# Four layers on one core: a bias table loaded from two queues, expert weights fetched two groups ahead, and a ninth tap spread over the accumulation

## The chip, the core and the metric

The kernel runs on one core of a Trainium2 chip. The metric is device time in microseconds (us) for one launch that computes all four layers. In the text PE is the matmul engine (TensorE), PEld its weight loads, DVE is VectorE, ACT is ScalarE, POOL is GpSimd, and SP is SyncE, which here only issues DMA transfers. A DMA transfer can be issued by SP, ACT or POOL; each has a queue of its own.

## The reference

The input is a map of 4 x 128 x 128 tokens with 128 channels, all fp32. Two layers follow each other, each of a convolution with attention and a mixture of experts, both with a residual:

```python
# layer 0
x = x + L0_conv(_ln_c(x), w_qkv, w_v, w_proj)
t = to_tokens(x); x = from_tokens(t + L0_ffn(_ln_t(t), gate_w, gate_b, weight1, weight2))
# layer 1
x = x + L1_conv(_ln_c(x), q_w, kv_w, pos_table, proj_w, proj_b)
t = to_tokens(x); x = from_tokens(t + L1_ffn(_ln_t(t), gate_w, gate_b, weight1, weight2))

# L0_conv, K2 = 9 taps, 4 heads of 32
att = softmax((x @ w_qkv.T).reshape(..., 4, 9, 9) * scale)     # per token, head: 9 x 9
v   = einsum('pij,bnpj->bnpi', w_v, patches_3x3(x))            # one 128x128 matrix per tap
out = einsum('bhnpq,bhnqd->bhnpd', att, v)                     # mix the taps
y   = overlap_add_3x3(out); return y @ w_proj.T

# ffn, 64 experts, each picks its 8 best tokens of a batch
probs = softmax(x @ gate_w.T + gate_b, axis=tokens); topv, topi = top_k(probs, 8)
pooled = einsum('bked,bke->bed', x[topi], topv)
h = gelu([pooled, 1] @ weight1[e]); o = [h, 1] @ weight2[e]    # 128 -> 512 -> 128 per expert
outputs[topi] += o * topv

# L1_conv: blocks of 8x8 tokens attend to a window of 14x14, 8 heads of 16,
# with a bias that is gathered from pos_table by relative place
attn = softmax(q @ k.T * scale + pos_table[rel]);  return (attn @ v) @ proj_w.T + proj_b
```

## The kernel before

The program is four phases, one after the other, with a barrier of all engines between them: `conv0_phase`, `ffn_phase` ("f0"), `conv1_phase`, `ffn_phase` ("f1"). Names in the profile carry the phase's letter: c for both convolutions, f for both expert phases. The order of each engine's work is written out by hand; engines wait for one another on semaphores, and an engine that waits holds everything behind it in its own program.

**conv0.** The map is cut into 68 steps of 8 rows (a loop of 17 rounds over 4 ring slots, so each engine's loop body holds four steps). In one step PE makes the attention logits of 8 rows (`logits(r)`, L510, two PSUM banks in turn), 18 "fills" of values (`fill(f)`, L528: four taps of eight tiles, in two PSUM banks `v_ps`), mixes taps with the attention (`accumulate(k, i)`), turns the next rows (`turn_x(g)`, L569, one bank) and projects (`project(g)`, L577). ACT copies every fill out of PSUM into `V` (L440). DVE takes the softmax of the logits and spreads the attention into band matrices (`make_band`, L225). The map of taps is awkward: eight of the nine taps fill the 128 partitions of a matmul four at a time, and the ninth is left over. So `accumulate(k, i)` for i = 0 to 3 runs 16 matmuls with 128 active rows and 32 columns (L550), and behind i = 3 stands a tail of 32 matmuls with 32 active rows and 32 columns for the ninth tap (L558), which read `V8` and `band8`.
**ffn.** A scan of 68 slots computes gate logits and per-chunk best tokens; then the 64 experts run in 8 groups of 8. Group g needs 2 MB of `w1`, 2 MB of `w2` and a small bias. They have two buffers, but SP issues the load of group g only behind `sp.wait_ge(pre_ready, g * 2)` and `sp.wait_ge(out_summed, g * 2)`, that is after group g - 1 is finished (L786 to L790). The load of group 0 is issued after the scan. In a group PE does the first product (L1079), ACT the gelu, PE turns (L1088) and does the second product (L1095), DVE keeps the result (L968).

**conv1.** Before its main loop the phase loads five weight tiles (L1270), then a bias table: 128 transfers, one for each partition, all issued by SP (`load_bias`, L1267). The first rows (`load(t)`, L1277) follow on the same queue. DVE waits for the whole table, makes three versions of it (L1409 to L1415), and only then takes the statistics of the first rows; PE and ACT then make the first two strips (L1628 to L1631, ACT's copies L1530), and the scores start (L1605).

Of the kernel before, what the change touches and what calls it, by code (L numbers as in the profile page):

```python
# [76 lines left out]
def conv0_phase(nc, xp, wqkvT, wvT, wprojT, x1):  # L77
# [7 lines left out]
    with ExitStack() as ctx:  # L85
# [4 lines left out]
        wraw = sb("wraw", [128, NPH * K2])  # L90
# [12 lines left out]
        xout = [sb(f"xout{i}", [128, SROWS, C]) for i in range(2)]  # L103
# [15 lines left out]
        V8 = sb("V8", [128, QTILES, C])  # L119
        band = [sb(f"band{i}", [128, QTILES, 2, HEADS0, BAND]) for i in range(2)]  # L120
        band8 = sb("band8", [128, QTILES, HEADS0, BAND])
# [3 lines left out]
        v_ps = ph.banks("v", 2)  # L125
        logit_ps = ph.banks("logit", 2)
        turn_ps, = ph.banks("turn", 1)
# [40 lines left out]
        FILLS = [(0, 0), (0, 1), (0, 2), (0, 3), (1, 0), (1, 4), (1, 1), (1, 5), (1, 2), (1, 3),  # L168
                 (2, 0), (2, 1), (2, 2), (2, 3), (3, 0), (3, 1), (3, 2), (3, 3)]
        NF = len(FILLS)  # L170
        DVE_CHAIN = 20
# [8 lines left out]
        def _(sp):  # L180
            sp.dma_start(wraw[:], wqkvT).then_inc(weights_in, 16)
# [5 lines left out]
            zeros = band8[:].rearrange("p j h l -> p (j h l)")[:, 0:rest * C].rearrange("p (r c) -> p r c", c=C)  # L187
# [3 lines left out]
            with sp.Fori(0, STEPS0 // RING, 1) as turn:  # L191
                for slot in range(RING):
# [5 lines left out]
                    sp.dma_start(xin[old][:], xp_rows[:, bass.ds(s * SROWS + (XP_IN + SROWS), SROWS), :]).then_inc(xin_loaded[old], 16)  # L198

                    sp.wait_ge(band_d, s * 8)  # L200
                    sp.wait_ge(band8_ready, s)
                    sp.dma_start(xres[u][:], xp_rows[:, bass.ds(s * SROWS + XP_RES, SROWS), :]).then_inc(xres_loaded[u], 16)
# [6 lines left out]
                    for k in range(QUARTERS):  # L209
                        js = slice(QTILES * k, QTILES * k + QTILES)  # L210
                        for q in range(4):
# [3 lines left out]
                        sp.dma_start(A8[old][32 * k:32 * k + 32],  # L215
                                     att_hbm[old][js, :, :, 8 * NPH:9 * NPH].rearrange("j g r x -> (g r) j x")).then_inc(A8_loaded[old], 16)
                    sp.wait_ge(z_added, s * 2 + 2)
                    sp.dma_start(x1_rows[:, bass.ds(s * SROWS + XP_RES, SROWS), :], xout[u][:]).then_inc(x1_stored[u], 16)
# [44 lines left out]
        def _(dve):  # L263
            for buf in (*xT[0], *xT[1], *xT[2], *xT[3], A[0], A8[0], V[1], V8, Y[0], Y[1], mask, band[1], acc_ps[1], band8):
                last = dve.memset(buf[:], 0.0)
# [13 lines left out]
            raw = wraw[:].rearrange("c (p h q) -> c q h p", p=K2, h=HEADS0)  # L279
# [7 lines left out]
            with dve.Fori(0, STEPS0 // RING, 1) as turn:  # L287
                for slot in range(RING):
# [45 lines left out]
                    def add_z(g):  # L334

                        dve.wait_ge(z_made, s * 2 + g + 1)
                        if g == 0:
                            dve.wait_ge(xres_loaded[u], (it + 1) * 16)
                            dve.wait_ge(x1_stored[u], it * 16)
                        rows = slice(4 * g, 4 * g + 4)  # L340
                        dve.tensor_tensor(xout[u][:, rows].rearrange("t r c -> t (r c)"), xres[u][:, rows].rearrange("t r c -> t (r c)"),  # L341
                                          z_ps[:], ALU.add).then_inc(z_added, 1)
# [36 lines left out]
                    def ninth_bands():  # L379

                        dve.wait_ge(A8_loaded[u], (it + u) * 64)
                        dve.wait_ge(acc_made, s * 4 + 1)
                        make_band(dve, band8[:].rearrange("p j h l -> p (j h) l"), A8[u][:].rearrange("p j x -> p (j x)"),
# [10 lines left out]
                    logit_row(3)  # L394
                    bands(0, 1)
# [3 lines left out]
                    ninth_bands()  # L399
# [20 lines left out]
        def _(act):  # L420
            act.wait_ge(consts_d, 2)
            act.sem_inc(v_kept, 2)
            act.sem_inc(xT_kept, 2)
            with act.Fori(0, STEPS0 // RING, 1) as turn:
                for slot in range(RING):
# [3 lines left out]
                    def keep_fill(f):  # L429

                        k, i = FILLS[f]
                        act.wait_ge(v_made, s * NF + f + 1)
                        if i < 4:
                            act.wait_ge(acc_made, s * 4 + k)
                            half_q, g = divmod(i, 2)
                            dst = V[k % 2][:, g, 4 * half_q:4 * half_q + 4, :]
                        else:
                            act.wait_ge(acc_made, s * 4 + 1)
                            dst = V8[:, 4 * (i - 4):4 * (i - 4) + 4, :]
                        act.activation(dst.rearrange("p j c -> p (j c)"), v_ps[f % 2][:], ACT.Copy).then_inc(v_kept, 1)  # L440
# [166 lines left out]
EG = 8  # L607
# [1150 lines left out]
```

## Time and profile before

| | us |
|---|---|
| median of the runs (3; 8684.43 to 8705.65) | 8691.21 |
| profiled execution, its own time | 8738.99 |
| span of that execution | 8735.5 |
| PE / PEld busy | 6911.3 / 5085.5 |
| DVE / ACT / POOL busy | 6222.5 / 4953.5 / 2851.8 |

The profile is of one execution, 0.5% longer than the median of the others. The page shows each engine's busy time over the span, and the span in 40 slices; the queries used below are the stretches of each phase, the instructions of one engine in order of time, the waits of one stretch, and the chain of work that ended last. A matmul's own duration is modelled and overlaps that of its neighbours, so starts are compared with starts. An idle time in brackets is the time that an engine stood still just before an instruction, and behind the arrow is what ended it; "issue" there means that no other engine's work did.

### The profile page before, as it was taken

The page shows a single profiled execution, that of the slowest core. Times are in us where ns is not written, and L with a number is a line of the kernel's source. Part 1 is how long each engine was busy: PE and PEld are TensorE (multiplying, and loading weights), DVE is VectorE, ACT ScalarE, POOL GpSimd, SP SyncE. Part 2 cuts the span into 40 slices and gives each one's busy share as a digit, 9 for nine tenths or more (in the row PEclk, how much of TensorE's full clock was granted, in tenths as well). Part 3 has the DMA queues.
Part 4 walks back from the last instruction along what each step waited for, and adds up shares of the span by engine and source line. Part 5 has one row for each costly group of instructions (what it writes and reads, how often), then busy time and mean ns, then how long its engine had stood idle before and what let it go on. Part 6 is the DMA issues. An engine that isn't in the chain of part 4 may idle for free. (4 is left out here: it accounts for less than half of the span.)

```text
span 8735.5 us, 363007 instructions
## 1 busy us (share of the span) xinstructions
PE 6911.3 (79%) x139406; PEld 5085.5 (58%) x139406; DVE 6222.5 (71%) x21391; ACT 4953.5 (57%) x15639; POOL 2851.8 (33%) x2702
## 2 busy tenths in 40 slices
PE   6888888888888886634399999999999999996634
PEld 5667666677677674313266666666666666663313
DVE  8788888888888887862366666666666666667852
ACT  3444444444444445620287878788787878886620
POOL 0000000000000002321266666666666666664321
PEclk9999999999999996555699999999999999996555
DMA  3333333333333333333011111111111111112332
GB/s 80 91 90 90 94 89 93 89 93 90 93 88 94 87 96 84 91 90 103 19 31 31 31 31 31 27 29 31 31 31 31 30 27 30 31 31 65 92 91 96
DMA packets 1061892, 562.27 MB, mean 64 GB/s; under 512 B 454208, under 2 KB 1007236, under 8 KB 1060160
## 3 DMA queue, kind: packets, MB, share of 16 engines
q1 hardware_dynamic: 1056064, 534.48, 23.6%
q8 instruction: 1151, 18.86, 0.9%
q0 software_dynamic: 4096, 4.17, 0.2%
q14 instruction: 581, 4.76, 0.2%
HBM read 374.78 MB, written 162.59 MB: 62 GB/s over the span
## 5 line engine op out<-in xcount | busy, mean ns | idle before, releaser
L1370 POOL TENSOR_TENSOR c_prob<-c_prob,c_inv 128x784 f32<-128x784 f32 x1030 | 1539.4, 1495 | 1381.8 <-DVE c_inv L1483 1381.8
L1567 ACT ACTIVATE c_prob<-c_score,c_low 128x196 f32<-128x196 f32 x4124 | 1828.6, 454 | 2.2 <-DVE c_low L1429 2.2
L440 ACT ACTIVATE c_V<-c_v_ps 128x512 f32<-128x512 f32 x1224 | 734.5, 600 | 1562.1 <-PE c_v_ps L528 1560.7
L528 PE MATMUL c_v_ps<-c_wv,c_xT 128*32 128x128 f32 x39168 | 1435.5, 284 | 154.2 <-issue 153.3
L528 PEld LDWEIGHTS c_v_ps<-c_wv,c_xT 128*32 128x32 f32 x39168 | 1170.3, 114 | 408.7 <-issue 281.1
L225 DVE TENSOR_TENSOR c_band<-c_A,c_mask 128x2016 f32<-128x2016 f32 x612 | 1365.2, 2249 | 2.3 <-DMA c_A<-att_hbm 2.0
L1617 PE MATMUL c_probT_ps<-c_ident,c_prob 128*112 128x128 f32 (+1 forms) x8224 | 1147.1, 284 | 0.0
L1617 PEld LDWEIGHTS c_probT_ps<-c_ident,c_prob 128*112 128x112 f32 (+1 forms) x8224 | 874.6, 129 | 245.5 <-issue 198.8
L1555 ACT ACTIVATE c_probT<-c_probT_ps 112x512 f32<-112x512 f32 x1028 | 615.3, 599 | 706.2 <-PE c_probT_ps L1617 706.0
L1483 DVE RECIPROCAL c_inv<-c_total 128x4 f32<-128x4 f32 x1030 | 179.7, 175 | 1147.3 <-ACT c_prob L1567 593.6
L1429 DVE CUSTOM_DVE_ANT_0 c_score<-c_score_ps,c_bias_in 128x196 f32<-128x196 f32 x3072 | 906.4, 350 | 0.8
L257 POOL TENSOR_TENSOR c_xT<-c_xT,c_keep 128x128 f32<-128x128 f32 x68 | 32.4, 476 | 2482.1 <-ACT c_xT L462 2482.1
L550 PE MATMUL c_acc_ps<-c_band,c_V 128*32 128x60 f32 x34816 | 748.6, 221 | 111.8 <-issue 100.3
L1567 ACT ACTIVATION_READ_ACCUMULATOR c_prob<-c_score,c_low 128x1 f32 x4124 | 814.0, 197 | 0.0
L550 PEld LDWEIGHTS c_acc_ps<-c_band,c_V 128*32 128x32 f32 x34816 | 652.8, 113 | 170.6 <-issue 150.3
L1500 DVE COPY c_probT<-c_probT_ps 112x512 f32<-112x512 f32 x1028 | 703.4, 684 | 15.2 <-PE c_probT_ps L1617 14.6
L1605 PE MATMUL c_score_ps<-c_kwin,c_q_pair 32*128 32x196 f32 x8256 | 645.3, 382 | 56.7 <-DVE c_low L1429 33.3
L1674 PE MATMUL c_both_ps<-c_probT,c_value 128*32 128x128 f32 x16432 | 673.7, 282 | 0.0
L318 DVE TENSOR_REDUCE c_peak<-c_logit_ps 128x36 f32<-128x324 f32 x544 | 267.4, 492 | 481.1 <-PE c_logit_ps L510 474.6
L1605 PEld LDWEIGHTS c_score_ps<-c_kwin,c_q_pair 32*128 32x128 f32 x8256 | 328.0, 186 | 432.0 <-issue 309.4
L510 PE MATMUL c_logit_ps<-c_wrot,c_xT 128*32 128x324 f32 x4352 | 478.5, 508 | 103.0 <-issue 60.2
L1674 PEld LDWEIGHTS c_both_ps<-c_probT,c_value 128*32 128x32 f32 x16432 | 392.4, 110 | 141.2 <-ACT c_probT L1555 10.1
(200 smaller groups left out, 11565.2 us busy)
## 6 DMA issues: line engine op xcount, KB each, us to landing
att_hbm<-c_att SPq DMA_DIRECT2D x136, 648.0 KB
c_A<-att_hbm SPq DMA_DIRECT2D x1088, 72.0 KB, 2.3
f_w<-L_w SPq DMA_DIRECT2D x32, 2048.0 KB
c_xin<-xp SPq DMA_DIRECT2D x69, 512.0 KB, 6.0
c_xres<-xp SPq DMA_DIRECT2D x68, 512.0 KB
x<-c_xout SPq DMA_DIRECT2D x68, 512.0 KB
f_xg<-x SPq DMA_DIRECT2D x68, 512.0 KB, 4.2
f_xg<-out SPq DMA_DIRECT2D x68, 512.0 KB, 4.1
```

The source lines that it names most:

```text
L225: return dve.tensor_tensor(out.rearrange("p j (r s) -> p j r s", s=K2), bcast(src.rearrange("p (j s) -> p j s", s=K2), 2, BAND // K2), bca ...
L440: act.activation(dst.rearrange("p j c -> p (j c)"), v_ps[f % 2][:], ACT.Copy).then_inc(v_kept, 1)
L528: last = pe.matmul(v_ps[f % 2][32 * p:32 * p + 32, C * t:C * t + C], xT[slot - 2][di][:, 4 * j + dj:4 * j + dj + 4, :].rearrange("c w r -> ...
L550: pe.matmul(place_of[32 * h:32 * h + 32, :, 4 * j:4 * j + 6], V[(k - 1) % 2][:, g, j, 32 * h:32 * h + 32], band[(k - 1) % 2][:, j, g, h, 0 ...
L1370: pool.tensor_tensor(prob[m % 4][:], prob[m % 4][:], bcast(inv[m % 4][:], 2, NKEY), ALU.mult).then_inc(prob_ready, 1)
L1429: last = dve.tensor_tensor_reduce(score[i % 2][:, p, :], score_ps[p][:, 0:NKEY], bias_of(i)[:, p].rearrange("q k r -> q (k r)"), 1.0, MASK ...
L1500: dve.tensor_copy(probT[m % 2][0:KEYS_A, 2:4].rearrange("k p h q -> k (p h q)"), probT_ps[1][0:KEYS_A, :]).then_inc(probT_kept_d, 1)
L1555: act.activation(probT[m % 2][0:KEYS_A, 0:2].rearrange("k p h q -> k (p h q)"), probT_ps[0][0:KEYS_A, :], ACT.Copy).then_inc(probT_kept_a, 1)
L1567: last = act.activation(prob[m % 4][:, p, :], score[m % 2][:, p, :], ACT.Exp, bias=low[m % 4][:, p:p + 1], scale=-1.0, accum_out=total[m % ...
L1605: last = pe.matmul(score_ps[p][:, 0:NKEY], q_pair[u % 2][32 * p:32 * p + 32, bc].rearrange("c h q -> c (h q)"), kwin[u % SLOTS][32 * p:32 ...
L1617: last = pe.transpose(probT_ps[half][0:keys, at:at + 128], prob[m % 4][:, p, KEYS_A * k:KEYS_A * k + keys], ident[:])
L1674: last = pe.matmul(att_ps[32 * p:32 * p + 32, :], value[:, (m % NBC + k) % 4, 32 * p:32 * p + 32], probT[m % 2][:, p, k, :], start=(k == 0 ...
```

## The change

Three phases are touched; the fourth runs the same function as the second.

In conv0 the tail of the ninth tap is taken apart: of its 32 matmuls four follow each of the eight j of the taps before them, so each `accumulate(k, i)` now holds 8 + 4 + 8 + 4. `V8` and `band8` get a second buffer, their two fills move from group k = 1 to k = 0, the band of the ninth tap is made one logit row earlier and loaded ahead of three quarters of the other attention. A third `v_ps` bank takes the place of the turn bank, and the turns use the two logit banks, which are free by then. The result is added in place in `xres` (no `xout`), and `wraw` lies in `att`.

In ffn the first two groups' weights are issued by ACT at the start of the phase, and SP issues group g when group g - 2 is finished.

In conv1 half of the bias table is issued by ACT, half by SP behind the first rows, and DVE makes the table's versions behind the statistics of the first two strips.

```diff
-        FILLS = [(0, 0), (0, 1), (0, 2), (0, 3), (1, 0), (1, 4), (1, 1), (1, 5), (1, 2), (1, 3),
+        FILLS = [(0, 0), (0, 1), (0, 4), (0, 2), (0, 3), (0, 5), (1, 0), (1, 1), (1, 2), (1, 3),
...
-        v_ps = ph.banks("v", 2)
+        v_ps = ph.banks("v", 3)
         logit_ps = ph.banks("logit", 2)
-        turn_ps, = ph.banks("turn", 1)
+        turn_ps = logit_ps
...
-                        pe.wait_ge(xT_kept, s * 2 + 1 + r // 4)
+                        pe.wait_ge(xT_kept, s * 2 + (2 if r else 1))
...
-                        if (k, i) == (1, 3):
+                        if (k, i) == (1, 0):
                             pe.wait_ge(band8_ready, s + 1)
-                            pe.wait_ge(v_kept, s * NF + 10)
                         for j in (2 * i, 2 * i + 1):
                             for g in range(2):
                                 for h in range(HEADS0):
...
-                        if i < 3:
-                            return
-                        for j in range(QTILES):
                             for h in range(HEADS0):
                                 last = pe.matmul(place_of[32 * h:32 * h + 32, :, 4 * j:4 * j + 6],
-                                                 V8[32 * kk:32 * kk + 32, j, 32 * h:32 * h + 32],
+                                                 V8[u if k else old][32 * kk:32 * kk + 32, j, 32 * h:32 * h + 32],
...
-                        pe.wait_ge(xT_kept, s * 2 + g + 2)
+                        pe.wait_ge(logits_read, s * SROWS + SROWS)
                         for r in range(4):
-                            last = pe.transpose(turn_ps[:, r:4 * W:4], xhat[:, 4 * g + r, :], ident[:])
+                            last = pe.transpose(turn_ps[g][:, r:4 * W:4], xhat[:, 4 * g + r, :], ident[:])
...
+WRING = 2
...
+        def load_weights(engine, g):
+
+            w = g % WRING
+            engine.dma_start(w1_sb[w][:], w1_g[g:g + 1, 0:C, :, :].rearrange("g d e h -> d (g e) h")).then_inc(w_loaded[w], 16)
...
+            for g in range(WRING, E // EG):
+                sp.wait_ge(pre_ready, (g - WRING + 1) * 2)
+                sp.wait_ge(out_summed, (g - WRING + 1) * 2)
+                load_weights(sp, g)
...
+            for g in range(WRING):
+                load_weights(act, g)
             with act.Fori(0, NSLOT // 2, 1) as it:
...
-            for t in range(3):
-                load(t)
+            load(0)
+            load_bias(sp, 0)
+            load(1)
+            load(2)
             load_residual(0, 0, 0)
...
-            act.wait_ge(bias_ready, 5)
+            load_bias(act, 1)
+            act.wait_ge(bias_ready, 2)
```

How this stands in each engine's program is shown at three places. First PE in conv0, where group (0, 3) of a step ends; `c0_acc_ps0` is the PSUM bank of the mixed taps, and x counts matmuls, two passes each. Before:

```order
L550 MATMUL c0_acc_ps0<-c0_band1,c0_V1 32x10x6 x16
L558 MATMUL c0_acc_ps0<-c0_band8,c0_V8 32x10x6 x32
L506 REGISTER_ALU
L507 REGISTER_ALU
L510 MATMUL c0_logit_ps0<-c0_wrot,c0_xT3_1 32x324 x4
```

and now, at the same place:

```order
L531 MATMUL c0_v_ps2<-c0_wv,c0_xT2_2 32x128 x16
L552 MATMUL c0_acc_ps0<-c0_band1,c0_V1 32x10x6 x8
L558 MATMUL c0_acc_ps0<-c0_band81,c0_V81 32x10x6 x4
L552 MATMUL c0_acc_ps0<-c0_band1,c0_V1 32x10x6 x8
L558 MATMUL c0_acc_ps0<-c0_band81,c0_V81 32x10x6 x4
L509 REGISTER_ALU
L513 MATMUL c0_logit_ps0<-c0_wrot,c0_xT3_1 32x324 x4
```

One run of 32 small-tile matmuls behind every fourth accumulate has become two runs of 4 inside every accumulate: 32 runs in a step where there were 4.

Second ACT at the start of an expert phase; `f_w_0` and `f_w_1` are the two weight buffers. Before:

```order
L987 UNCONDITIONAL_BRANCH
L991 UNCONDITIONAL_BRANCH
L991 ISA
L998 ACTIVATE f_logit<-f_gate_ps,f_gate_b 128x512
L1002 ACTIVATE f_xT<-f_turn_ps 128x512 x2
```

and now:

```order
L758 DMA f_w_0<-L_w 128x8x512
L759 DMA f_w_0<-L_w 128x8x512
L762 DMA f_bias_0<-L_w 4x2x512 x4
L758 DMA f_w_1<-L_w 128x8x512
L759 DMA f_w_1<-L_w 128x8x512
L762 DMA f_bias_1<-L_w 4x2x512 x4
L999 UNCONDITIONAL_BRANCH
L999 ISA
L1006 ACTIVATE f_logit<-f_gate_ps,f_gate_b 128x512
```

Twelve transfers stand ahead of ACT's first activation of the scan.

Third SP at the start of conv1; `c_xs` are the first rows. Before:

```order
L1270 DMA c_proj_b<-proj_b 128x128
L1267 DMA c_bias_top<-table 1x56x14 x128
L1277 DMA c_xs<-x 128x8x128 x3
L1285 DMA c_xres<-x 8x8x128 x16
L1304 UNCONDITIONAL_BRANCH
```

and now:

```order
L1278 DMA c_proj_b<-proj_b 128x128
L1283 DMA c_xs<-x 128x8x128
L1271 DMA c_bias_top<-table 1x56x14 x64
L1283 DMA c_xs<-x 128x8x128 x2
L1291 DMA c_xres<-x 8x8x128 x16
```

The other 64 transfers of the table stand at the head of ACT's program of this phase, ahead of its first copy of a strip.

## Rows read from the trace of the kernel before

**Rows 1.** Conv0: stretch, length, busy PE, PEld, DVE, ACT, POOL; clock, DMA share, GB/s.

```profile
50.00:3366.00 3316.00, 2731.40 (x97160) 2312.38 (x97156) 2723.40 (x4192) 1422.69 (x2597) 172.17 (x204) 0.95 0.36 91
```

**Rows 2.** PE in one conv0 step: start, us, engine, line, tiles, passes.

```profile
1506.98 0.61 PE L550 MATMUL c_acc_ps<-c_band,c_V 128*32 128x60 f32 x32
1507.41 0.82 PE L510 MATMUL c_logit_ps<-c_wrot,c_xT 128*32 128x324 f32 x8
...
1545.96 0.60 PE L550 MATMUL c_acc_ps<-c_band,c_V 128*32 128x60 f32 x32
1546.50 1.04 PE L558 MATMUL c_acc_ps<-c_band,c_V 32*32 32x60 f32 x64
1547.47 0.83 PE L510 MATMUL c_logit_ps<-c_wrot,c_xT 128*32 128x324 f32 x8
...
1556.11 0.71 PE L558 MATMUL c_acc_ps<-c_band,c_V 32*32 32x60 f32 x35
1557.78 0.61 PE L558 MATMUL c_acc_ps<-c_band,c_V 32*32 32x60 f32 x29 [0.97 <-issue]
```

**Rows 3.** Waits in conv0, 1000 to 2450 us: total us, times, longest.

```profile
DVE c_peak L318 <- PE c_logit_ps L510: 214.5, 73, 10.2
...
PE c_v_ps L528 <- issue: 67.6, 73, 3.2
PE c_acc_ps L558 <- issue: 61.7, 55, 3.3
PE c_acc_ps L550 <- issue: 39.5, 43, 3.2
PE c_logit_ps L510 <- issue: 29.4, 8, 3.8
...
PE c_turn_ps L569 <- ACT c_xT L462: 25.8, 30, 0.9
PE c_z_ps L577 <- DVE c_xout L341: 21.9, 22, 2.1
```

**Rows 4.** The page: PE's instructions, and the queue that brings instructions (packets, MB).

```profile
PE 6911.3 (79%) x139406; PEld 5085.5 (58%) x139406; DVE 6222.5 (71%) x21391; ACT 4953.5 (57%) x15639; POOL 2851.8 (33%) x2702
...
q8 instruction: 1151, 18.86, 0.9%
```

**Rows 5.** Two expert groups of f0: PE's first products, SP's issues.

```profile
4000.23 3.64 PE L1079 MATMUL f_sum_ps<-f_w,f_pooledT 128*32 128x512 f32 x16 [15.24 <-DMA f_bias<-L_w]
...
4008.09 0.39 SPq L786 DMA_DIRECT2D f_w<-L_w  x1
...
4009.14 4.41 SPq L790 DMA_DIRECT2D f_bias<-L_w  x4
...
4023.26 3.64 PE L1079 MATMUL f_sum_ps<-f_w,f_pooledT 128*32 128x512 f32 x16 [15.28 <-DMA f_bias<-L_w]
```

**Rows 6.** The chain that ended last, in f1: first and last of eight groups.

```profile
8455.26 3.69 PE f_sum_ps L1079 x16
...
8621.86 3.69 PE f_sum_ps L1079 x16
```

**Rows 7.** A stretch with a group's load alone; columns as in the first group.

```profile
3940.00:3945.00 5.00, 0.00 (x0) 0.00 (x0) 0.00 (x0) 0.00 (x0) 0.00 (x0) 0.51 1.07 383
```

**Rows 8.** ACT in the first slot of f0's scan, its first expo.

```profile
3387.04 0.72 ACT L1007 ACTIVATE f_expo<-f_logit,f_minus_best 128x512 f32<-128x512 f32 x1 [7.47 <-DVE f_minus_best L882]
```

**Rows 9.** The start of conv1: SP's issues, a DVE memset, ACT's first copy, DVE's first score.

```profile
4161.62 0.37 SPq L1270 DMA_DIRECT2D c_wq<-wqT  x1
...
4163.93 84.61 SPq L1267 DMA_DIRECT2D c_bias_top<-table  x128
4164.05 1.62 DVE L1397 MEMSET c_xwin<- 128x1876 f32 x1 [0.34 <-issue]
...
4263.47 0.71 ACT L1530 ACTIVATE c_xwin<-c_strip_ps 128x512 f32<-128x512 f32 x1 [208.91 <-PE c_strip_ps L1628]
...
4298.97 0.06 DVE L1485 MEMSET c_spare<- 128x1 f32 x1 [19.18 <-PE c_score_ps L1605]
```

More of the change, by code:

```diff
@@ L263, in _ @@
         def _(dve):
-            for buf in (*xT[0], *xT[1], *xT[2], *xT[3], A[0], A8[0], V[1], V8, Y[0], Y[1], mask, band[1], acc_ps[1], band8):
+            for buf in (*xT[0], *xT[1], *xT[2], *xT[3], A[0], A8[0], V[1], *V8, Y[0], Y[1], mask, band[1], acc_ps[1], *band8):
                 last = dve.memset(buf[:], 0.0)
@@ L462, in keep_x @@
                             last = act.activation(xT[slot][di][:, 1:W + 1, first + 1 - di:end + 1 - di],
-                                                  turn_ps[:].rearrange("c (w r) -> c w r", r=4)[:, :, first - 4 * g:end - 4 * g], ACT.Copy)
+                                                  turn_ps[g][:].rearrange("c (w r) -> c w r", r=4)[:, :, first - 4 * g:end - 4 * g], ACT.Copy)
                         last.then_inc(xT_kept, 1)
@@ L1080, in _ @@
                                              pooledT[:, g * EG + 4 * i + j, :],
[L1081 removed]
+                                             w1_sb[g % WRING][:, 4 * i + j, :], start=True, stop=True, tile_position=(0, 32 * j),
                                              skip_group_check=True)
@@ L1255, in bias_of, with load_bias @@
             return (bias_top if u == 0 else bias_bot if u == BODY - 1 else bias_in)[:, v]
+        def load_bias(engine, h2):
+            for qr in range(BS):
+                for qc in range(BS):
+                    q = h2 * BS * BS + qr * BS + qc
+                    a, b = WIN - 1 - HALO - qr, WIN - 1 - HALO - qc
+                    engine.dma_start(bias_top[q:q + 1, 0], table[h2:HEADS1:2, b:b + WIN, a:a + WIN].unsqueeze(0)).then_inc(bias_loaded, 16)
         block = ctx.enter_context(nc.Block())
@@ L1460, in _ @@
                     strip_moments(g, step)
+            dve.wait_ge(bias_loaded, 128 * 16)
+            then(dve.tensor_scalar(bias_in[:, 1], bias_top[:, 0], -1.0, None, ALU.mult))
+            dve.tensor_copy(bias_in[:, 0], bias_in[:, 1])
+            then(dve.tensor_copy(bias_in[:, 2], bias_in[:, 1]))
+            dve.memset(bias_in[:, 0, :, 0:HALO, :], MASKED)
+            then(dve.memset(bias_in[:, 2, :, WIN - HALO:WIN, :], MASKED))
+            dve.tensor_copy(bias_top[:], bias_in[:])
+            then(dve.tensor_copy(bias_bot[:], bias_in[:]))
+            FIRST = c[0]
             def turn_of(n, i):
```

104 lines of the change are left out of this document (41 added, 63 removed).

## The prediction

> **What bounds the kernel now.** I first read the stretches of the phases. Conv0 takes 3316 us, 68 steps of 48.8 us, at a granted clock of 0.95 with PE busy 82% and DVE 82% [rows 1]; no engine is full, so the waits decide. They come next [rows 3]: of 30 steps (the turn waits 30 times, once a step), DVE stands 214.5 us, 7.2 a step, for PE's logits, while PE waits for DVE and ACT only 21.9 and 25.8 us. So PE sets the step. Its own stops are the four rows "<- issue": 198 us in 179 stops, 6.6 us a step in 6.0 stops of 1.1 us. What they are shows in order of time: a run of 64 small passes breaks off after 35 and goes on 0.97 us late [rows 2], in the middle of a run, where the program has no wait. I take it that the instructions had not arrived. PE has 139406 matmuls and as many weight loads, and queue q8 brought 1151 packets of instructions [rows 4]: 242 instructions or 121 passes a packet, if nearly all are PE's. A step has 1432 passes (18 fills of 32, 512 of L550, 256 of L558, 64 logits, 16 and 8), so 11.8 packets, and about half of the packets come late.
>
> The expert groups are bound by their loads: PE begins a group at 4000.23, SP issues the next load at 4008.09, and PE stands 15.28 us until 4023.26 [rows 5]. Eight starts in f1 lie 166.6 us apart, 23.8 a group [rows 6]. Conv1 begins with 84.61 us in which SP issues the table, and ACT's first copy has waited 208.91 us [rows 9].
>
> **Conv0: the spread ninth tap.** The matmuls are the same in number. What changes is how often PE goes from 128-row tiles to 32-row tiles and back. Start to start, 32 passes of L550 take 0.43 us where logits follow (1506.98 to 1507.41), but 0.54 us where L558 follows (1545.96 to 1546.50): 0.11 us for going over. The 64 passes of L558 take 0.97 us (1546.50 to 1547.47); at L550's pace they would take 0.86: 0.11 us for going back [rows 2]. An excursion costs 0.22 us. Before, a step has 4; after, 8 in each of 4 groups, 32. The 28 more cost 6.2 us a step, 419 us over 68 steps, if nothing hides them.
>
> The Trainium skill has a rule for this: "TensorEngine Tiling (Array Packing)", section "Key Properties", says that changing the tiling mode drains the engine, while changing the tile alone does not. The trace agrees, by those 0.11 us each way; by that rule alone all 419 us would stand in the sum, and conv0 would end 313 us later after the two waits below.
>
> The late instructions hide part of it. If a packet's instructions take longer to run, the next packet has more time to come. 6.2 us over 11.8 packets is 0.53 us a packet; each of the 6.0 stops, 1.1 us long on the mean, can give up that 0.53 us, together 3.2 us. So 3.0 us a step stay.
>
> Two waits of PE go. `turn_x(1)` no longer shares its bank with `turn_x(0)`: 25.8 / 30 = 0.9 us. `project(1)` waits for DVE, 21.9 / 30 = 0.7 us; DVE's work is unchanged while PE comes to that place later, so the wait is covered. Together 1.6 us. The ninth band stands one logit row earlier, as its first matmul does; DVE, which waits 7.2 us a step, covers it. The two fills that move are in the step either way, the third bank only loosens ACT's copies, SP's order of loads moves no byte more, and the in-place result takes nothing away from anyone: zero each, with DVE's and SP's idle time as the cover. Were that gone, the price would be the order of one band, 2 us a step, and I leave it in the range.
>
> The step so changes by 3.0 - 1.6 = +1.4 us, 68 steps by +95 us. The two ends: nothing hidden, 6.2 - 1.6 = +4.6 us, +313 us; all hidden and both waits gone, -1.6 us, -109 us. I take the middle one because the stops are counted and half of the packets show one. Two more buffers are cleared before the loop, each near the 1.62 us of a memset of 1876 columns [rows 9]: +3 us.
>
> **The expert phases.** A load now has the run of one group more to hide in, but is no shorter. It lands 15.2 us after its issue, and a lone load moves 383 GB/s [rows 5, 7]; 2 x 2.1 MB and the bias need about 11.4 us at that rate, so loads that follow each other land 11.4 us apart at the least. A group runs 7.9 us. From the end of group 0: group 1 is there and ends at 7.9; load 2, issued at 0, lands at 15.2 and its group ends at 23.1; load 3, issued at 7.9, lands behind load 2 at 26.6, ends at 34.5; load 4 (issued at 23.1) lands at 38.3; then 11.5 us each: group 7 ends at about 81. Before, seven groups take 166.6 us. So -85 us a phase, and what is late next is the load's own rate, not PE. Bounds: 7 x 7.9 = 55 us if the rate doubled (-111), and 7 x 15.2 = 106 if two loads took one another's rate (-60).
>
> Against this, ACT issues 12 transfers before its first activation. SP takes from 4008.09 to 4013.55 for six, 5.5 us [rows 5], so 11 us; ACT's first exponential waited 7.47 us for DVE [rows 8], which covers most: 3.5 us stay, and some 3 us for the first rows, which share the engines with 8.4 MB. I take 6 us a phase; the bounds are 0 and 25 us (11 us uncovered plus half of the 22 us that the 8.4 MB take). Both phases: 2 x (-85 + 6) = -158 us.
>
> **Conv1.** A transfer of the table takes 84.61 / 128 = 0.66 us to issue. Both queues now issue 64, in 42.3 us. No row shows an issue by ACT: the lower bound is 0.39 us, one of SP's other issues [rows 5], the upper 1.32 us, if the two queues take turns. At SP's own price ACT is free at 4161.6 + 42.3 = 4203.9. Its first copy then stands there and not at 4263.47, since PE's first turn is made long before. What follows is a chain of PE and ACT with 35.5 us to the first score at 4298.97 [rows 9]. SP's second rows come 42 us after the first, in time for the second strip, and DVE's versions of the table fit into the 19.18 us that it waits for the first score. So -59 us; by the bounds -17 (ACT free at 4246) to -77.
>
> **The sum.** +95 + 3 - 158 - 59 = -119 us. The profiled execution takes 8738.99 us (span 8735.5 and 3.5 around it) and would take 8620; the runs' median is 48 us lower, 8691.2, and I forecast 8572 us.
>
> **The rivals.**
> *The drains add in full.* PE's stops might not shrink: the packets may be late because data transfers hold them up at fixed times, and not by PE's pace. Then conv0 has 4.6 us more a step, +313 us, and the kernel takes 8691 + 313 + 3 - 158 - 59 = 8790 us, slower. For it: every excursion cost its 0.11 us twice in the rows. Against it: stops of about one in two packets speak for a supply only just too slow. It decides from +3.2 us a step on, where conv0 eats the 217 us of the rest. The rule of the Trainium skill named above points to this one.
> *The drains are free.* If nearly every packet is what PE waits for, also where PE's other waits now hide that, the drains fit in. Conv0 then loses only its two waits: -109 us, in all 8368 us. For it: 6.6 us of stops a step is just over the 6.2 us added. Against: half of the packets come without a stop, and there the drains must show.
> *The loads help less.* Two queues take turns in conv1 (-17), and the early weights hold up the scan (25 us a phase): 8691 + 95 + 3 - 120 - 17 = 8652 us. For it: nothing in this trace shows two queues of a kind at work at once. Against: the DMA engines move little while the table is issued, and the scan's loads leave room.
>
> **How the numbers follow.** The forecast has 0.50, the drains in full 0.17, the free drains 0.18, the weak loads 0.15. Two kernels closer than 0.3% (26 us) can't be told apart here. Faster: 0.48 of the forecast, all of the free drains, 0.08 of the weak loads: 0.74. Same: 0.02, 0.03 of the drains in full, 0.05 of the weak loads: 0.10. Slower: 0.14 and 0.02: 0.16. The forecast's own range is 8500 to 8660 us. The range that should hold 8 in 10 reaches from near the free drains to short of the full ones: 8390 to 8775 us.
>
> **What would show it.** In the profile after: each L558 run of 8 passes lies between two runs of 16, with about 0.11 us more at each side; PE's stops "<- issue" fall from 6.6 to about 3.4 us a step; the waits for `c_turn_ps` and `c_z_ps` are gone; a conv0 step takes 50.2 us. Group starts in f0 and f1 lie 11 to 12 us apart from the third on. The first score of conv1 comes about 137 - 59 = 78 us after its first transfer. The prediction is wrong if the step comes out under 47 or over 52 us, or if groups stay 20 us apart.

## The result, and the profile after

The changed kernel takes 8558.85 us (median of 4 runs, 8535.86 to 8568.18), the kernel before in the same comparison 8690.72 us: a ratio of 0.9843 with a 95% interval of 0.9823 to 0.9863, or -132 us. A second comparison, on another chip (run e5 below), gave 8574.9 for 8732.6 us: 0.9819 (0.9804 to 0.9835), -158 us. The forecast was 8572 us, -119.

The profiled execution of before was 48 us above the median of its runs, and that of after 23 us below. Their difference, 201 us, is therefore 70 us too large, and what one profile says of a stage is good to some 15 to 20 us in conv0 (the conv0 of after ended between 3363 and 3399 us in five profiles) and 10 us in conv1's main loop, as the repeats below show. First the page after, which answers to [rows 4]:

```profile
PE 7209.5 (84%) x139406; PEld 5144.9 (60%) x139406; DVE 6221.1 (73%) x21393; ACT 4955.2 (58%) x15639; POOL 2848.7 (33%) x2702
...
q8 instruction: 1151, 18.86, 0.9%
q10 hardware_dynamic: 12352, 17.24, 0.6%
```

The same number of matmuls and the same packets of instructions, but PE is busy 298 us more in a span that is 201 us shorter. That comes with the spreading: run e4 below, which takes back the spreading alone, has PE busy 6874.1 us, the changed kernel beside it (e5) 7240.9. So a drain counts as busy time, and a higher busy share is no sign of more work. Queue q10 is ACT's and new. The waits of conv0 from 1000 to 2450 us (engine, what it waited for: total us, times, longest) answer to [rows 3]:

```profile
DVE c_peak L323 <- PE c_logit_ps L513: 226.6, 80, 9.3
...
PE c_logit_ps L513 <- issue: 29.8, 10, 4.0
PE c_z_ps L578 <- DVE c_xres L345: 26.9, 26, 1.3
PE c_acc_ps L552 <- issue: 25.3, 22, 3.1
PE c_acc_ps L552 <- DVE c_band L229: 12.6, 17, 1.7
PE c_v_ps L531 <- issue: 8.6, 11, 1.4
PE c_acc_ps L558 <- issue: 5.0, 4, 2.9
```

PE's four rows "<- issue" fall from 198 us to 68.7, from 6.6 to 2.3 us a step. The turn's wait is gone. The wait for `c_z_ps` has stayed (21.9 before, 26.9 now), and the one for a band has grown (12.6 us; 5.2 before).

That these stops are instructions that have not arrived, which the prediction assumed, the packets in the traces bear out. In this stretch of the kernel before, q8 brought 349 packets, 11.8 a step. PE broke off 172 times for more than 0.5 us inside a run of one line, and the middle eight in ten of these breaks ended 1.26 to 1.65 us behind the end of a q8 packet; a moment taken at random lies 0.4 to 3.9 us behind one. In the kernel after there are 36 such breaks.

Taken from the starts of a step's first logits in the records, steps 5 to 66 take 48.64 us on the mean, where they took 48.85. Kernels with the same conv0 differ by as much: 48.63 to 48.85 with that of before in three profiles, 48.64 to 49.21 with that of after in five.

The new order of PE, one accumulate of 48 passes (start, us, engine, line, tiles, passes):

```profile
1502.06 0.39 PE L552 MATMUL c_acc_ps<-c_band,c_V 128*32 128x60 f32 x16
1502.39 0.31 PE L558 MATMUL c_acc_ps<-c_band,c_V 32*32 32x60 f32 x8
1502.62 0.42 PE L552 MATMUL c_acc_ps<-c_band,c_V 128*32 128x60 f32 x16
1502.97 0.31 PE L558 MATMUL c_acc_ps<-c_band,c_V 32*32 32x60 f32 x8
1503.21 0.83 PE L513 MATMUL c_logit_ps<-c_wrot,c_xT 128*32 128x324 f32 x8
```

From 1502.06 to 1503.21 it takes 1.15 us. At the pace of [rows 2] without a change of tiles, the 32 wide passes would take 0.43 and the 16 narrow ones 0.22 us. So two excursions cost 0.50 us, 0.25 each.

PE's first products of the expert groups of f1 (start, us, and in brackets PE's wait), the first and the last three of the eight, answer to [rows 6]:

```profile
8337.21 3.32 PE L1087 MATMUL f_sum_ps<-f_w,f_pooledT 128*32 128x512 f32 x16 [0.69 <-ACT f_pooledT L1030]
...
8397.12 3.64 PE L1087 MATMUL f_sum_ps<-f_w,f_pooledT 128*32 128x512 f32 x16 [4.66 <-DMA f_bias<-L_w]
...
8408.76 3.38 PE L1087 MATMUL f_sum_ps<-f_w,f_pooledT 128*32 128x512 f32 x16 [3.90 <-DMA f_bias<-L_w]
...
8420.53 3.64 PE L1087 MATMUL f_sum_ps<-f_w,f_pooledT 128*32 128x512 f32 x16 [4.27 <-DMA f_bias<-L_w]
```

The last groups lie some 12 us apart, and the eight starts span 83.3 us for the 166.6 of before. In front of each of these PE now waits 3.9 to 4.7 us for the load. The stretch from 8360 to 8420 us, in the columns of [rows 1], shows the load's own rate behind it, 348 GB/s at a DMA share of 0.99:

```profile
8360.00:8420.00 60.00, 34.96 (x440) 17.31 (x440) 9.83 (x20) 11.70 (x20) 0.00 (x0) 0.78 0.99 348
```

But each phase begins later. ACT at the start of f0 (q behind an engine's name marks the issue of a transfer):

```profile
3374.02 0.43 ACTq L758 DMA_DIRECT2D f_w<-L_w  x1
3374.49 0.59 ACTq L759 DMA_DIRECT2D f_w<-L_w  x1
3375.11 5.21 ACTq L762 DMA_DIRECT2D f_bias<-L_w  x4
3380.34 0.40 ACTq L758 DMA_DIRECT2D f_w<-L_w  x1
3380.77 6.44 ACTq L759 DMA_DIRECT2D f_w<-L_w  x1
3387.24 8.60 ACTq L762 DMA_DIRECT2D f_bias<-L_w  x4
3396.12 0.69 ACT L1006 ACTIVATE f_logit<-f_gate_ps,f_gate_b 128x512 f32<-128x512 f32 x1 [43.94 <-issue]
```

The twelve transfers occupy ACT for 21.8 us, and its first activation stands right behind the last. Counted from the phase's first transfer, the first group begins 16.2 us later than before, in f0 as in f1.

Conv1's start answers to [rows 9]: both queues issue 64 transfers at 0.73 us each, ACT's first copy follows ACT's last, and the first score comes 82.20 us after the first transfer (137.35 before).

```profile
4094.11 0.37 SPq L1278 DMA_DIRECT2D c_wq<-wqT  x1
...
4094.12 46.57 ACTq L1271 DMA_DIRECT2D c_bias_top<-table  x64
...
4097.73 46.67 SPq L1271 DMA_DIRECT2D c_bias_top<-table  x64
...
4140.80 0.71 ACT L1539 ACTIVATE c_xwin<-c_strip_ps 128x512 f32<-128x512 f32 x1 [153.84 <-issue]
...
4176.31 0.06 DVE L1493 MEMSET c_spare<- 128x1 f32 x1 [13.12 <-PE c_score_ps L1614]
```

### The profile page after: what moved, and what is told of

The parts are those of the page before. It is cut to its first block and busy times, and to the rows that moved or that the text cites. A ratio compares the mean times of both kernels' runs of the same rounds, so it can differ in the third digit from the quotient of the medians.

```text
span 8534.1 us, 362886 instructions
## 1 busy us (share of the span) xinstructions
PE 7209.5 (84%) x139406; PEld 5144.9 (60%) x139406; DVE 6221.1 (73%) x21393; ACT 4955.2 (58%) x15639; POOL 2848.7 (33%) x2702
## 5 line engine op out<-in xcount | busy, mean ns | idle before, releaser
L531 PE MATMUL c_v_ps<-c_wv,c_xT 128*32 128x128 f32 x39168 | 1337.8, 279 | 16.0 <-issue 15.9
L531 PEld LDWEIGHTS c_v_ps<-c_wv,c_xT 128*32 128x32 f32 x39168 | 1094.7, 112 | 252.0 <-issue 127.0
L552 PE MATMUL c_acc_ps<-c_band,c_V 128*32 128x60 f32 x34816 | 926.5, 221 | 85.9 <-issue 56.9
L552 PEld LDWEIGHTS c_acc_ps<-c_band,c_V 128*32 128x32 f32 x34816 | 672.3, 110 | 231.6 <-issue 119.6
L558 PE MATMUL c_acc_ps<-c_band,c_V 32*32 32x60 f32 x17408 | 681.0, 225 | 19.0 <-issue 18.4
```

Of the source, the lines that this page charges most:

```text
L531: last = pe.matmul(v_ps[f % 3][32 * p:32 * p + 32, C * t:C * t + C], xT[slot - 2][di][:, 4 * j + dj:4 * j + dj + 4, :].rearrange("c w r -> ...
L552: pe.matmul(place_of[32 * h:32 * h + 32, :, 4 * j:4 * j + 6], V[(k - 1) % 2][:, g, j, 32 * h:32 * h + 32], band[(k - 1) % 2][:, j, g, h, 0 ...
L558: last = pe.matmul(place_of[32 * h:32 * h + 32, :, 4 * j:4 * j + 6], V8[u if k else old][32 * kk:32 * kk + 32, j, 32 * h:32 * h + 32], ban ...
```

## The experiments

All twelve in one table; each ratio and difference is against the kernel before on the same chip in the same session. The runs stand on three chips (e1 to e4; e5 to e8 and e12; e9 to e11), on which the kernel before took 8731.8, 8732.3 to 8732.6 and 8738.2 us. "Step" is conv0's, as above.

| run | kernel | us | ratio (95%) | difference | step |
|---|---|---|---|---|---|
| e1 | before + conv0's part | 8752.3 | 1.0027 (1.0015 to 1.0039) | +21 | 48.73 |
| e2 | before + experts' part | 8602.4 | 0.9852 (0.9837 to 0.9867) | -129 | 48.83 |
| e3 | before + conv1's part | 8669.8 | 0.9933 (0.9919 to 0.9946) | -62 | 48.63 |
| e4 | changed, ninth tap in a tail | 8522.4 | 0.9758 (0.9742 to 0.9775) | -209 | 48.18 |
| e5 | changed | 8574.9 | 0.9819 (0.9804 to 0.9835) | -158 | 48.98 |
| e6 | changed, excursions doubled | 9038.1 | 1.0343 (1.0327 to 1.0358) | +305 | 55.95 |
| e7 | changed, first weights by SP | 8551.9 | 0.9787 (0.9772 to 0.9801) | -181 | 49.21 |
| e8 | changed, projection later | 8511.1 | 0.9744 (0.9731 to 0.9758) | -222 | 48.09 |
| e9 | e7 + e8 | 8489.2 | 0.9707 (0.9691 to 0.9722) | -249 | 48.25 |
| e10 | e9 with the tail of e4 | 8444.9 | 0.9662 (0.9649 to 0.9675) | -293 | 47.65 |
| e11 | changed, table all by SP | 8627.8 | 0.9876 (0.9857 to 0.9894) | -110 | 49.05 |
| e12 | e10, table split 80 and 48 | 8432.4 | 0.9657 (0.9642 to 0.9672) | -300 | 47.29 |

### The three parts, each alone (e1 to e3)

Each is the kernel before with one function of the changed kernel put in: the whole first convolution, the whole expert phase, the whole second convolution. The core of each:

```diff
 # e1: a narrow run behind every two wide ones, not once a group
-                        if i < 3:
-                            return
-                        for j in range(QTILES):
 # e2: the first two groups' weights by ACT, the others two ahead
+            for g in range(WRING):
+                load_weights(act, g)
 # e3: the table from two queues, behind the first rows
+            load(0)
+            load_bias(sp, 0)
+            load_bias(act, 1)
```

> The kernel before with the first convolution's part of the change alone (spread ninth tap, two sets of its buffers, three value banks, turn in the logit banks); experts and second convolution as before. Theory A, the drains are paid but the late instructions and the waits give back about as much, and what then holds the step is VectorE at project(1): 0 to -15 us against before, some 8675 to 8691 us, and the step within 0.3 us of before. Theory B, the prediction's sum with a larger hidden part was wrong and the two profiles flatter the change, since the profiled run of before was a long one: +50 to +95 us, some 8740 to 8786. Theory C, the waits that go are worth more than the drains: -50 us or more.

Measured: +21 us (13 to 34 by the interval). Theory A said none or a small gain, B +50 to +95; the number lies between, closer to A: by the time of the kernel the drains are very nearly given back, not quite. The step alone can't show it: 48.73 us in e1, and 48.63 in e3 and 48.83 in e2, whose conv0 is that of before.

> The kernel before with the experts' part alone (weights two groups ahead, the first two groups issued by ScalarE). By the stretches of the two profiles: group starts 80 to 83 us shorter in each phase, the scan begun some 16 us later because ScalarE issues for 22 us: 2 x (-82 + 16) = -131 us, some 8560 us. By the prediction's terms -158 us, some 8533. The rival that the shorter groups come from calmer DMA queues of that run and not from the ring: -100 us or less of a gain.

Measured: -129 us, as read from the stretches of the profiles. The groups are faster here too (86.9 and 86.5 us for eight starts), so they did not come from a calm run. The prediction's own terms would have been 29 us too good.

> The kernel before with the second convolution's part alone (bias table from two queues, behind the first rows; its versions made later). By the prologue alone -55 us, some 8636 us. If the 11.6 us by which the main loop of the second convolution is shorter in the profile of after belong to the change too, -67 us, some 8624. If the two queues had only done well in that one run: -17 to -40 us.

Measured: -62 us (-47 to -71). Its first score comes 82.77 us after the first transfer, 54.6 us sooner. The 7 us more are within the interval. The 11.6 us by which conv1's main loop was shorter in the profile of after are not the change's: from the first score's product to f1's first gate product, and less ScalarE's 22 us of issuing where it has them, that loop took 3643 to 3659 us in these kernels, whichever conv1 they had.

The parts add up to -170 us; the whole gave -158 in e5, on another chip, and -132 in the first comparison. With three parts each known to about 12 us, no loss among them can be told from e5; 38 us lie between their sum and the first comparison, and what makes them is open.

### Are the drains paid? The tail and the double (e4 to e6)

e4 has everything of the change except the spreading:

```diff
+                        if i < 3:
+                            return
+                        for j in range(QTILES):
                             for h in range(HEADS0):
```

> The changed kernel with the ninth tap's 64 matmuls of a group back in one tail behind the fourth run, so 4 instead of 32 excursions a step; buffers, fills, banks and waits stay as changed. Theory A (VectorE at project(1) and the late instructions hold the step, so the drains have no price left): within 15 us of the changed kernel, 8545 to 8575 us, and PE's stops in mid run back at 6 us a step. Theory B (the drains are paid in part, the waits won pay for them): faster by 50 us or more, 8510 or less. If spreading itself gains something (the ninth tap's matmuls give the packets time to arrive): slower by 30 us or more.

Measured: 8522 us, 53 us under the changed kernel (e5); each against the kernel before on its own chip, 51 us. Theory B holds: with 4 excursions a step PE's stops are back, yet the step is shorter. Waits of e4, 1000 to 2450 us:

```profile
PE c_acc_ps L552 <- issue: 64.4, 63, 3.6
PE c_v_ps L531 <- issue: 54.1, 52, 2.9
PE c_logit_ps L513 <- issue: 47.3, 23, 4.0
PE c_acc_ps L561 <- issue: 39.5, 40, 1.6
PE c_z_ps L581 <- DVE c_xres L345: 25.1, 22, 2.2
```

The four "<- issue" rows hold 205 us, 6.8 a step, against 73.4 us in e5, 2.5 a step (16.7, 15.2, 30.3 and 11.2 us in the same order): 4.3 us a step that the spreading takes out of the stops. Its drains cost that and about 0.8 us more, and what PE's clock gives back besides (worked out below).

> The changed kernel itself, on one chip with the next three and with the kernel before. The three parts alone gave +21, -129 and -62 us. If they add up, -170 us; by the first measurement of the whole, on another day or chip, a ratio of 0.984 or -136 us. A difference of 30 us between the two would mean that the parts hinder each other.

Measured: -158 us, between the two.

e6 goes the other way, 64 excursions a step:

```diff
                             for g in range(2):
                                 for h in range(HEADS0):
                                     pe.matmul(place_of[...], V[...], band[...], ...)
-                            for h in range(HEADS0):
+                                for h in ((0, 1), (2, 3))[g]:
                                 last = pe.matmul(place_of[...], V8[...], band8[...], ...)
```

> The changed kernel with the ninth tap's matmuls spread further: two behind each run of eight of the wide ones, not four behind each sixteen. 64 excursions a step for 32, each 0.22 us; the matmuls are the same in number. Theory A (drains are real; the first 28 were hidden because PE's late instructions and its waits gave way): only 2.3 us of such stops and about 1.1 us at project(1) are left a step, so of the 7 us added about 3.6 to 4.7 show: +240 to +320 us against the changed kernel. Theory B (a drain costs nothing at the end, whatever the number, since instructions never come faster than PE needs): within 30 us of the changed kernel. Nothing hidden: +480 us.

Measured: 9038 us, 463 us over e5, near the 480 of "nothing hidden" and above theory A's 240 to 320. Its waits, same stretch, and one accumulate of its PE:

```profile
PE c_logit_ps L513 <- issue: 21.2, 6, 3.8
PE c_acc_ps L557 <- issue: 1.3, 3, 0.8
PE c_acc_ps L552 <- issue: 1.1, 3, 0.5
PE c_v_ps L531 <- issue: 0.8, 2, 0.4
```

```profile
1503.50 0.28 PE L552 MATMUL c_acc_ps<-c_band,c_V 128*32 128x60 f32 x8
1503.72 0.30 PE L557 MATMUL c_acc_ps<-c_band,c_V 32*32 32x60 f32 x4
...
1505.12 0.29 PE L557 MATMUL c_acc_ps<-c_band,c_V 32*32 32x60 f32 x4
1505.34 0.82 PE L513 MATMUL c_logit_ps<-c_wrot,c_xT 128*32 128x324 f32 x8
```

From 1503.50 to 1505.34 it takes 1.84 us, 0.69 more than with two excursions: each of the two added costs 0.34 us, not 0.22. Sixteen accumulates make 11.0 us a step. The step grew by 7.0 (55.95 for 48.98). What went in return: in e5 PE waited for instructions 73.4 us in the stretch, 2.5 us a step, here 24.4 us, 0.9 a step of the longer kind, and the waits for the projection (28.0 us) and the bands (7.9 us) are gone, 1.2 us: 2.8 us; the rest, about 1.2 us, no wait locates, and some 0.4 of it can be PE's clock (below). So theory A's hidden part was right in kind and near in size (3.4 us expected, 4.0 hidden), and its price of an excursion was too low. Theory B, that a drain costs nothing at the end, falls. The stops in mid run are now all but gone, while the stop at the logits stands as in the other kernels: it comes once in four steps, at the start of the loop body, and takes 3.5 to 3.8 us on the mean whatever PE's pace (before, after, e4, e6, e8).

### What held the step: the projection (e8)

```diff
-                            if (k, i) in ((2, 0), (3, 0)):
+                            if (k, i) in ((2, 0), (3, 1)):
                                 project(k - 2)
```

> The changed kernel with the second of the two projections of a step one run of the accumulation later, (3, 1) for (3, 0). PE waits there for VectorE's addition about 1.1 us a step and could do 48 matmuls (1.15 us) and a fill meanwhile. If this wait holds the step: -0.8 to -1.1 us a step, -55 to -75 us against the changed kernel. If VectorE itself holds the step (its wait for logits is in the same step, 7.5 us): the wait shows up at another place and the time stays within 15 us.

Measured: 8511 us, -64 against e5. The wait for `c_z_ps` is gone from the list of PE's waits. What is left there, but for 2.1 us behind ACT, is:

```profile
PE c_acc_ps L552 <- issue: 36.8, 28, 3.1
PE c_logit_ps L513 <- issue: 29.8, 8, 4.1
PE c_acc_ps L558 <- issue: 11.8, 11, 2.4
PE c_acc_ps L552 <- DVE c_band L229: 6.2, 10, 1.1
PE c_v_ps L531 <- issue: 3.2, 6, 1.4
```

28.0 us in 30 steps were 0.9 us a step; 68 steps of 0.9 are 63 us. The wait was worth its full length: PE's order set the step, and but for 6 us at the bands VectorE is in time for PE everywhere.

### ScalarE's transfers (e7)

```diff
-            for g in range(WRING, E // EG):
-                sp.wait_ge(pre_ready, (g - WRING + 1) * 2)
-                sp.wait_ge(out_summed, (g - WRING + 1) * 2)
+            for g in range(E // EG):
+                if g >= WRING:
+                    sp.wait_ge(pre_ready, (g - WRING + 1) * 2)
+                    sp.wait_ge(out_summed, (g - WRING + 1) * 2)
                 load_weights(sp, g)
 # and in ScalarE's program
-            for g in range(WRING):
-                load_weights(act, g)
```

> The changed kernel with the first two expert groups' weights issued by SyncE behind the scan's loads and candidates, and none by ScalarE. If ScalarE's 22 us of issuing is what delays the scan, -16 us a phase: about -32 us against the changed kernel. If the first rows are late because 8.4 MB share the engines with them, the time moves to the first group instead: within 10 us of the changed kernel, or slower, since the weights of groups 0 and 1 now load at the scan's end, by up to 2 x 15 us.

Measured: 8552 us, -23 against e5. The start of f0 there, ACT and SP's first transfer of the phase:

```profile
3398.61 0.38 SPq L769 DMA_DIRECT2D f_gate<-L_gate_wT  x1
...
3409.42 0.69 ACT L1005 ACTIVATE f_logit<-f_gate_ps,f_gate_b 128x512 f32<-128x512 f32 x1 [20.05 <-DVE f_place L854]
...
3418.26 0.72 ACT L1014 ACTIVATE f_expo<-f_logit,f_minus_best 128x512 f32<-128x512 f32 x1 [7.18 <-DVE f_minus_best L889]
```

ACT's first exponential comes 19.65 us after the phase's first transfer, and the wait of 7.18 us for DVE in front of it is that of [rows 8]. The first group begins 515.5 and 515.2 us after the first transfer of f0 and f1, as before the change (515.7 and 515.4) and 16 us sooner than in e5, and the groups still start 12 us apart. So the delay was ScalarE's issuing, and the group loads lose next to nothing by starting behind the scan. These two stages give the 32 us that were expected; that the kernel gained only 23 lies within what conv0, the same in both, differs by from profile to profile (its step 49.21 us here, 48.98 in e5).

### Together (e9, e10)

Their edits are those of e7, e8 and, in e10, e4.

> The changed kernel (ninth tap spread as changed) with the second projection one run later and the first expert weights issued by SyncE. Alone these two gave -64 and -23 us against the changed kernel (8575 us). They lie in different phases, so they should add: about 8488 us.

Measured: 8489 us, -249 against the kernel before for the -245 of the sum. They add.

> As the run before, with the ninth tap's matmuls back in one tail a group. Beside the changed kernel the tail alone gave 8522 for 8575 us. If what the tail saves is the part of the drains that nothing hides, it comes off here too, and in full: -40 to -55 us against the spread version, about 8435 to 8450 us. If the wait at project(1) was what the spread's drains collided with, so that without that wait the late instructions can hide all of them, the two versions come out within 15 us of each other.

Measured: 8445 us, 44 us under e9. With the wait at the projection gone, the tail gains what it gained before. What the spreading costs is its own drains, not a collision with that wait.

### Conv1's table (e11, e12)

e11 takes the second queue away, with SyncE's rows first:

```diff
-            load(0)
-            load_bias(sp, 0)
-            load(1)
-            load(2)
+            for t in range(3):
+                load(t)
+            for h2 in range(2):
+                load_bias(sp, h2)
 # and in ScalarE's program
-            load_bias(act, 1)
```

> The changed kernel with the whole bias table issued by SyncE, behind its three loads of rows; ScalarE issues none and is free from the start. Theory A (issuing is what the first score waits for, at 0.66 us a transfer whatever the engine): about 13 us of row loads, 128 x 0.66 = 85 us, and some 6 us of VectorE's versions, so the first score comes 101 to 106 us after the first transfer, 20 to 24 us later than in the changed kernel (82 us) and 31 to 36 us earlier than before (137). Theory B (it was ScalarE's wait for the table that cost the time, and the order alone mends it): within 8 us of the changed kernel.

Measured: -110 us where e5 has -158, so 48 us lost; the first score comes 136.17 us after the first transfer, 54 us later than in e5 (82.17). Both theories missed. SP's queue in e11 shows why:

```profile
4121.37 41.83 SPq L1283 DMA_DIRECT2D c_xs<-x  x3
4163.24 84.62 SPq L1271 DMA_DIRECT2D c_bias_top<-table  x128
```

I had priced three loads of rows at 13 us. `load(1)` and `load(2)` each begin with a wait until the strip ahead is normalised, and the table stood behind those waits: 41.8 us. Then come 84.6 us of issuing, 1.5 us until DVE has the last row and 5.8 us of DVE's versions. That the table's issue bounds the first score is seen; that its order alone is worth nothing is not, since this order was a bad one.

e12 uses that: e10 with ScalarE's share cut to 48, and SyncE's split around the second rows.

```diff
             load(0)
-            load_bias(sp, 0)
+            load_bias(sp, 0, 32)
             load(1)
+            load_bias(sp, 32, 80)
             load(2)
 # and in ScalarE's program
-            load_bias(act, 1)
+            load_bias(act, 80, 128)
```

> As e10 (tail, second projection later, first weights by SyncE), with the 128 table transfers split anew: ScalarE issues 48, SyncE 32 behind the first rows, then the second rows, then 48. The first score waits for two chains: ScalarE's first copy after its last transfer plus 35.5 us, and SyncE's last transfer plus about 1.5 us of flight and 6 us of VectorE's versions. At 0.73 us a transfer ScalarE is free 35 us after the start, the second rows go out 27 us after it and the table is complete at about 62 + 8 = 70. So the first score comes about 71 us after the first transfer, 11 us earlier than the 82 us of e10, and the kernel takes about 8434 us. If the second rows' own work sets the end and not the issues, less than 4 us come off.

Measured: 8432 us, the fastest of all, 300 us under before. The first score comes 74.5 us after the first transfer, 8.4 us sooner than in e10 (82.9), for 11 expected. What is missing lies behind ScalarE's first copy: from there the chain takes 39.1 us, not 35.5, and ScalarE waits 10.08 us in it for POOL's `c_q_pair` where it waited 6.45 in e10. Each against the kernel before on its own chip, e12 has gained 7 us on e10, less than profiles of one conv0 differ by, so only the stage shows the gain.

## Why the prediction came out as it did

The total was near (8572 for 8559), and the range held it. Step by step it was not: two terms of the sum missed in opposite directions, conv0 by 77 us and the experts by 29, so that the total came this near is partly luck; in the second comparison the gain was 158 us for the 119 forecast. Of the prediction's own signs, PE's stops came to 2.3 us a step (3.4 forecast), the step to 48.64 us (50.2) and the first score of conv1 to 82.2 us (78); the wait for `c_z_ps` was to go and stayed.

**Conv0, +98 us forecast (+95 and +3 for memsets), +21 us measured (e1).** The mechanism stood: drains added, late instructions giving way. The term that failed is the part that the stops hide, 3.2 us of 6.2 a step. It had spread the drains evenly, 0.53 us for each packet of instructions, and let each stop of 1.1 us give up that much. But drains and stops do not lie evenly. The stops at the logits did not move (29.4 us before, 29.8 after), and the other three rows fell from 168.8 to 38.9 us, by 77% and not by half: 4.3 us a step. A second size was off, against this: an excursion costs 0.25 us in the changed kernel. 32 of these less the former 4 of 0.22 make 7.1 us a step. With the turn's wait (0.9, as forecast) 5.2 of them are accounted for; the projection's and the bands' waits took back 0.4. By the time of e1 0.25 us remain (17 us without the memsets, over 68 steps), so some 2 us a step are hidden elsewhere.

About half of these can be PE's clock, which the prediction quoted (0.95) and put at nothing. In the kernel before it falls to its lower level after PE has stood; the two stretches behind the row, in the columns of [rows 1], hold 32 passes of L528 each, the first at the lower level (0.50), the second at the full one:

```profile
1016.68 1.31 PE L510 MATMUL c_logit_ps<-c_wrot,c_xT 128*32 128x324 f32 x8 [3.77 <-issue]
```

```profile
1017.77:1019.47 1.70, 1.70 (x36) 1.59 (x32) 1.28 (x4) 0.00 (x0) 0.00 (x0) 0.50 0.26 49
1025.43:1026.30 0.87, 0.87 (x36) 0.86 (x32) 0.87 (x1) 0.00 (x0) 0.00 (x0) 1.00 0.76 170
```

And conv0 of e1, for the 0.95 of [rows 1]:

```profile
50.00:3366.00 3316.00, 3069.07 (x97300) 2392.68 (x97296) 2724.46 (x4206) 1429.27 (x2598) 172.44 (x204) 0.97 0.36 90
```

The traces' clock records have the lower level for 4.2 to 5.3 us of a step in three kernels with the conv0 of before, 2.5 to 3.3 in five with that of after (2.7 in e5), 3.9 in e4 and 1.8 in e6. PE does half the work in that time, so fewer stops give back up to 1.0 us a step from before to after. This is an estimate from these numbers, and no run changes the clock alone. The other half I leave open.

**The wait at the projection, -0.7 us a step forecast, +0.2 measured.** I had argued that PE would come there later while DVE's work stayed. The step did not grow, so PE did not come later by what I had counted on, and the cover that I named did not exist. e8 shows what the wait is worth once it really goes: 64 us.

**"Drains add in full", the rival on the slow side.** For the change it was wrong (+21 for +313 us), but e4 and e6 show how it becomes right: the 28 more excursions cost 44 to 53 us net (e10 beside e9, e4 beside e5), since most of their time is given back in stops, and the 32 after that 463 us. The Trainium skill, "TensorEngine Tiling (Array Packing)", section "Key Properties", says that going from one tiling mode to another drains the engine. The trace agrees, with 0.25 to 0.34 us for there and back; how much of it the time shows was decided by the stops that it takes away.

**The experts, -158 us forecast, -129 measured (e2).** The groups came out nearly as worked out: 85.6 and 83.3 us for 81, at the load's own rate, as forecast. (The sum has 11.4 us for a load; the 4160 KB of a group take 11.1 at 383 GB/s, and some 12 were measured.) The term that failed is ACT's early issue: 6 us a phase forecast, 16.2 measured, within its bounds of 0 to 25. I had priced 12 issues by SP's rows (11 us); they took 21.8 us in ACT's queue. Two by two the rows above differ: the first group's six took 6.3 us, as SP's did, the second's 15.5 us. e7 shows that these transfers need not be ACT's.

**Conv1, -59 us forecast, -62 measured (e3), -55 in the stage.** This step was right in its chain as well: ACT free after its half, then 35.5 us to the first score (4140.80 to 4176.31). An issue cost 0.73 us with both queues at work for the 0.66 forecast, so a rival in which the two take turns (1.32) is out. The Trainium skill, "Trainium Kernel Development and Optimization", section "Key Constraints", says that issuing transfers from several engines saves only the sequencer's issue time; the trace agrees: a single issue costs no less, and of the 55 us in the stage 38 are 46.7 us of issuing for 84.6. The other 17 are what stood behind the table before and does so no longer: its versions, the first rows and their statistics.

## What to carry to other kernels

Before work is spread to fill an engine's small stops, price what each piece adds at the place where it falls, and then try the unspread order with the same buffers: here the buffers and the freed wait gained about 18 us (e4's -209 less the -191 of e2 and e3, and known no better than to some 20 us), and the spreading cost 44 to 53. A wait of 0.9 us in each step, in the middle of the busiest engine's order, was worth 64 us and one changed number; look for the wait that stands after the change, not only for the one that the change removes. And a transfer that waits for something in front of it takes every transfer behind it along: price a queue by its waits, not by its issues.

## What the hardware showed that was not expected

- An excursion of PE from 128-row to 32-row tiles and back cost 0.22 us with 64 passes in it, 0.25 with 8, and 0.34 for each one added when it had 4.
- PE's stops for instructions depend on its own pace: 6.6 us a step at 4 excursions, 2.3 to 2.5 at 32, and 0.9 at 64, where little but the stop of 3.5 us at the start of the loop body is left.
- The six transfers of a group took ACT 6.3 us to issue, and those of the next group, right behind with the first group's weights under way, 15.5 us.
- Two queues that issue small transfers at the same time each took 0.73 us a transfer, one queue alone 0.66.
- PE's granted clock rose as its stops went (1000 to 2450 us: 0.95 before, 0.97 changed, 0.98 in e6), and 32 passes that take 0.87 us took 1.70 at the lower level.
